# Adaptive-layernorm attention and expert block: attention row maxima 16 steps ahead, routing and late projections re-placed

## The edit

AHEAD goes from 18 to 16. In the lead the V projections, the gate rows and the Q/K projections stand at other steps, Q and K of a late group in two steps rather than one. The second round's transpose moves from turn 0 to turn 1. In the last turns the lag of the V products behind the scores goes from 3 to 2 to 1. At the start VectorE takes the second group's statistics after the sigmoid of `c`. In the expert visits GpSimd gets the last group's `rstd_of` ahead of `scale_last(4)`, and the routing pieces, gate transposes, residuals and norms of both entries stand at other half visits.

```diff
@@ -27,7 +27,7 @@
     ROUNDS = 2 * PAIRS
     STEPS = ROUNDS * KT
-    AHEAD = 18
+    AHEAD = 16
     PARTS = 3
     R0 = 2 * 3 * D
@@ -224,13 +224,21 @@
         TAIL = (STEPS - AHEAD + 2) // 3
 
+        def upto(j, slot):
+
+            lag = LAG if j < TAIL + 2 else 2 if j < TAIL + 4 else 1
+            return min(3 * j - lag + (2 if slot == 0 else 3), STEPS)
+
         def attend_places():
 
-            places, waiting, since = {}, [], 0
+            places, waiting, since, added = {}, [], 0, 0
             for place in range(7 * TURNS):
                 since += 1
                 j, slot = divmod(place, 7)
-                waiting += {0: [3 * j - LAG, 3 * j - LAG + 1], 3: [3 * j - LAG + 2]}.get(slot, [])
+                if slot in (0, 3):
+                    end = upto(j, slot)
+                    waiting += range(added, end)
+                    added = max(added, end)
                 while waiting and (waiting[0] % KT or since >= REST):
                     i = waiting.pop(0)
@@ -537,12 +545,14 @@
             split_weights(3)
             rstd_of(GB, G)
-            weights(4)
+            split_weights(4)
+            rstd_of(GB + 1, G)
+            scale_last(4)
+            weights(5)
             split_rows(GB)
-            rstd_of(GB + 1, G)
-            weights(5)
+            weights(6)
             split_rows(GB + 1)
-            for v in range(6, VISITS):
+            for v in range(7, VISITS):
                 weights(v)
 
@@ -597,16 +607,15 @@
                     upper_part((n + 2) // 2, n % 2)
             modulate(GB, 0, GATE, 0, 1)
+            v_by_heads(0)
             modulate(GB + 1, 0, AV, 0, 1)
             for j in range(2):
                 upper_part(GB, j)
-            v_by_heads(0)
+            v_by_heads(1)
             act.wait_ge(mod_mm, 3)
             nc.scalar.copy(g_raw[:, :, :, :], ps[:, AV, :].rearrange("p (m b e) -> p m b e", m=2, b=B)).then_inc(gates_raw, 1)
-            v_by_heads(1)
             for j in range(2):
                 upper_part(GB + 1, j)
-            v_by_heads(2)
 
             def rows_of_max(u):
@@ -615,6 +624,7 @@
 
             rows_of_max(0)
+            v_by_heads(G - 2)
             v_by_heads(G - 1)
 
@@ -650,7 +660,7 @@
                 if 2 * j < CLUSTERS:
                     exponentials(6 * j, 2)
-                if j == 0:
+                if j == 1:
                     rows_of_max(1)
                 if j == TAIL + 4:
@@ -692,24 +702,23 @@
             act.wait_ge(b12_in, 32)
             hidden1(0, 0)
+            gate_columns(0)
             hidden1(0, 1)
             for s in range(VISITS):
...
                     hidden1(s + 1, 0)
                 hidden2(s, 0)
-                if s == 0:
-                    gate_columns(0)
-                if s == 2:
-                    modulate(GB, G, free_bank(GB), 3, 4)
+                if s == 5:
+                    route_exponent(1)
+                if s == 7:
+                    gate_columns(1)
                 if s + 1 < VISITS:
                     hidden1(s + 1, 1)
                 hidden2(s, 1)
+                if s == 2:
+                    modulate(GB, G, free_bank(GB), 3, 4)
                 if s == 3:
                     modulate(GB + 1, G, free_bank(GB + 1), 3, 4)
-                if s == 4:
-                    route_exponent(1)
-                if s == 6:
-                    gate_columns(1)
                 if s == NX + BEHIND:
                     sums_out(0)
@@ -775,9 +784,8 @@
                                         ALU.subtract).then_inc(rdy, 1)
 
-            for g in range(GB):
-                dve.wait_ge(x_in[g], 16)
-                ln_stats(x_sb, g)
+            dve.wait_ge(x_in[0], 16)
+            ln_stats(x_sb, 0)
 
             dve.wait_ge(exp_c, 1)
@@ -791,6 +799,8 @@
                 nc.vector.tensor_scalar(modT1[:, m, :], modT[:, m, :], 1.0, None, ALU.add).then_inc(mod_rdy, 1)
 
+            dve.wait_ge(x_in[1], 16)
+            ln_stats(x_sb, 1)
             ln_norm(x_sb, 0, 0)
             modulation(slice(0, 2), 1, GATE)
@@ -926,27 +936,26 @@
                     weigh(s - 1, 0)
                 if s == 0:
+                    reciprocals(GB + 1)
                     residual(GB)
                 if s == 1:
...
                 if s == 2:
                     residual(GB + 1)
-                if s == 3:
-                    ln_norm(x2, GB + 1, G)
-                if s == 5:
-                    route_first(1)
+                if s == 6:
+                    route_second(1)
                 if s + 1 < VISITS:
                     split_h1(s + 1, 1)
+                if s == 1:
+                    ln_norm(x2, GB, G)
                 if s >= 1:
                     weigh(s - 1, 1)
-                if s == 0:
-                    reciprocals(GB + 1)
-                if s == 1:
-                    ln_norm(x2, GB, G)
+                if s == 2:
+                    ln_norm(x2, GB + 1, G)
                 if s == 4:
                     route_logits(1)
                 if s == 5:
-                    route_second(1)
+                    route_first(1)
                 if s == NX + BEHIND + 1:
                     add_back(0)
@@ -975,9 +984,10 @@
                 ins.then_inc(xnT_mm, 1)
 
-            def project_qk(g):
+            def project_qk(g, *which):
                 pe.wait_ge(hT_rdy, g + 1)
-                for j, m in enumerate((q_mm, k_mm)):
+                for j in which:
+                    m = (q_mm, k_mm)[j]
                     if g == 2:
                         pe.wait_ge(rest_rdy, 2 + j + 1)
@@ -1018,7 +1028,7 @@
                 xn_transposes(g, 0, g)
             for g in range(GB):
-                project_qk(g)
+                project_qk(g, 0, 1)
             modulation(range(2, 6), 1)
             xn_transposes(GB, 0, GATE)
@@ -1080,26 +1090,29 @@
                     pe.wait_ge(rest_rdy, 2)
                 row_scores(i, 0)
-                if i == 0:
+                if i < 2:
+                    project_v(2 * i)
+                    project_v(2 * i + 1)
+                if i == 2:
                     xn_transposes(GB + 1, 0, AV)
-                if i == 1:
-                    project_qk(GB)
-                if 2 <= i < 4:
-                    project_v(2 * i - 4)
-                    project_v(2 * i - 3)
-                if i == 4:
-                    gate_rows()
-                if 5 <= i < 7:
+                if i in (3, 4):
+                    project_qk(GB, i - 3)
+                if i in (5, 6):
                     project_v(2 * i - 6)
                     project_v(2 * i - 5)
                 if i == 7:
-                    project_qk(GB + 1)
-                if 8 <= i < 16:
-                    project_v(i)
+                    gate_rows()
+                if i in (8, 9):
+                    project_qk(GB + 1, i - 8)
+                if 10 <= i < 14:
+                    project_v(i - 2)
+                if 14 <= i < 16:
+                    project_v(2 * i - 16)
+                    project_v(2 * i - 15)
                 if i == KT + 4:
                     pe.wait_ge(gates_raw, 1)
                     max_transpose(0)
-                if i == 14:
+                if i == 13:
                     value_bias()
             pe.wait_ge(v_rdy, G)
@@ -1239,6 +1252,7 @@
             pe.wait_ge(probs_rdy, 2 * STEPS)
             pe.wait_ge(o_rdy, ROUNDS)
+            gate_transposes(0)
             spread_sums(GB)
             for s in range(VISITS + BEHIND):
@@ -1250,20 +1264,17 @@
                     if (s, j) == (0, 0):
                         project_out(GB)
-                    if (s, j) == (0, 1):
-                        gate_transposes(0)
                     if (s, j) == (1, 0):
                         spread_sums(GB + 1)
                     if (s, j) == (2, 0):
+                        project_out(GB + 1)
                         xn_transposes(GB, G, free_bank(GB))
-                    if (s, j) == (1, 1):
-                        project_out(GB + 1)
                     if (s, j) == (3, 0):
                         xn_transposes(GB + 1, G, free_bank(GB + 1))
...
                         gate(GB)
                         gate(GB + 1)
-                    if (s, j) == (6, 0):
+                    if (s, j) == (7, 0):
                         gate_transposes(1)
                     if (s, j) == (NX + BEHIND, 1):
```

## What the kernel has to compute

```python
h = _layernorm(x) * (1 + ca) + sa
x = x + ga * attention(h)          # softmax(q @ k.T / sqrt(8)) @ v, 16 heads, then w_out, b_out
h = _layernorm(x) * (1 + cb) + sb
probs = softmax(h @ gate_w.T + gate_b)
cw = probs where among the two largest, else 0
for e in range(8):
    f = relu(h @ w1[e] + b1[e])
    f = relu(f @ w2[e] + b2[e])
    out = out + cw[..., e:e+1] * (f @ w3[e] + b3[e])
x = x + gb * out
```

## Where the time went without the edit

| item | value |
|---|---|
| median of three runs | 477.01 us (474.79 to 479.07) |
| profiled execution, its own time | 472.91 us |
| its span | 471.0 us |
| PE, DVE, ACT, POOL busy | 91%, 84%, 76%, 33% |
| `tile_max` on DVE, 128x1024, x256 | 295.9 us busy, mean 1216 ns |
| `probs` on ACT, x341 | 264.9 us busy, mean 808 ns |
| stretch 75 to 300 us: DVE, PE, ACT busy | 220.80, 219.30, 203.76 of 225 us |
| stretch 393 to 399 us: PE busy, granted clock | 6.00 of 6 us, 0.57 |
| stretch 399 to 415 us: PE busy, granted clock | 12.35 of 16 us, 1.00 |
| one product pair of L1039 and the maximum that waits for it | start 206.18 us, start 206.82 us |

### Profiler output for the unedited kernel

How to read it: one execution, slowest core, us unless ns; L and a number is a source line. 1 busy time by engine, 2 the same in 40 slices (tenths; PEclk the granted TensorE clock), 3 DMA queues, 4 the chain that set the end, 5 groups by cost and what they waited for, 6 DMA issues and landing times.

```text
span 471.0 us, 9850 instructions
## 1 busy us (share of the span) xinstructions
PE 427.7 (91%) x3598; PEld 168.2 (36%) x3598; DVE 393.9 (84%) x523; ACT 358.1 (76%) x552; POOL 155.9 (33%) x318
## 2 busy tenths in 40 slices
PE   2798699999999999999999999999999796979996
PEld 1443122222222222222222222222344554656663
DVE  4879499999999999999999999999765573767474
ACT  1552598989999899898998989899687663648682
POOL 5805867221323121412121212121153234615330
PEclk9986599999999999999999999999999897989999
DMA  6134003113122132230321312200000331326433
GB/s 152 27 45 65 2 6 38 22 25 37 17 32 27 21 37 38 27 53 9 38 40 25 38 17 31 34 12 5 5 5 8 108 122 49 123 64 181 122 132 97
DMA packets 26298, 22.77 MB, mean 48 GB/s; under 512 B 8788, under 2 KB 21114, under 8 KB 26250
## 3 DMA queue, kind: packets, MB, share of 16 engines
q1 hardware_dynamic: 23434, 21.12, 22.1%
q0 software_dynamic: 2528, 0.43, 0.6%
q10 hardware_dynamic: 288, 0.59, 0.5%
HBM read 13.33 MB, written 1.11 MB: 31 GB/s over the span
## 4 chain that ended last, share of the span: by engine, by line
DVE 51%; PE 35%; POOL 5%; issue 4%; ACT 2%; DMA 1%; SPq 0%; ACTq 0%; POOLq 0%
DVE tile_max L754 45%; PE ps L1071 6%; PE ps L1170 5%; PE ps L1146 4%; PE ps L1156 4%; PE ps L1057 4%; PE ps L1039 3%; PE ps L985 2%; DMA x_sb<-in_L_attn_qkv_dram 1%; PE ps L975 1%; DVE neg_max L761 1%; PE ps L1121 1%; PE ps L1113 1%; PE ps L1167 1%; DVE xn L747 1%
## 5 line engine op out<-in xcount | busy, mean ns | idle before, releaser
L754 DVE TENSOR_REDUCE tile_max<-ps 128x2 f32<-128x1024 f32 x256 | 295.9, 1216 | 13.5 <-PE ps L1039 13.5
L637 ACT ACTIVATE probs<-ps 128x1024 f32<-128x1024 f32 x341 | 264.9, 808 | 38.5 <-PE ps L1057 33.1
L1071 PE MATMUL ps<-probs,VS 128*9 128x256 f32 x2048 | 143.3, 383 | 0.0
L1057 PE MATMUL ps<-QS,KS 51*128 51x512 bf16 x512 | 135.8, 386 | 2.6 <-DVE bout_bc L853 1.1
L1039 PE MATMUL ps<-KS,QS 48*128 48x512 bf16 x512 | 121.4, 393 | 10.1 <-DVE tile_max L754 3.9
L1071 PEld LDWEIGHTS ps<-probs,VS 128*9 128x9 f32 x2048 | 39.5, 89 | 79.3 <-issue 51.2
L431 POOL DMA_DIRECT2D QS<-max_rows x64 | 35.6, 558 | 86.7 <-ACT max_rows L615 86.7
L1057 PEld LDWEIGHTS ps<-QS,KS 51*128 51x128 bf16 x512 | 33.8, 94 | 67.1 <-issue 34.5
L1039 PEld LDWEIGHTS ps<-KS,QS 48*128 48x128 bf16 x512 | 25.7, 93 | 75.9 <-DVE tile_max L754 46.1
L816 DVE TENSOR_TENSOR h_parts<-h1T,h_parts 128x512 fp32r<-128x512 f32 x32 | 25.5, 799 | 32.6 <-ACT h_parts L675 32.4
L421 POOL TENSOR_TENSOR max_parts<-neg_max,zeros 128x8 bf16<-128x8 f32 x32 | 6.3, 196 | 124.4 <-DVE neg_max L761 124.4
(11 more groups left out here) (125 smaller groups left out, 335.0 us busy)
## 6 DMA issues: line engine op xcount, KB each, us to landing
q_parts<-cw_rows_dram SPq DMA_DIRECT2D x16, 512.0 KB, 3.8
w<-in_L_ffn_w_dram SPq DMA_DIRECT2D x32, 64.0 KB, 2.3
attnT<-o_sb SPq DMA_DIRECT2D x126, 8.0 KB
KS<-k_parts SPq DMA_DIRECT2D x30, 48.0 KB
QS<-q_parts SPq DMA_DIRECT2D x30, 48.0 KB
x_sb<-in_L_attn_qkv_dram SPq DMA_DIRECT2D x4, 256.0 KB, 5.4
QS<-max_rows POOLq DMA_DIRECT2D x64, 3.0 KB, 2.0
w3s<-in_L_ffn_w_dram SPq DMA_DIRECT2D x16, 64.0 KB, 1.9
```

The costliest lines, as they stand in the source:

```text
L637: nc.scalar.activation(probs[:, first % NH:first % NH + wide, :], ps[:, bank:bank + wide, :], ACT.Exp, scale=SCALE).then_inc(probs_rdy, wide)
L754: nc.vector.tensor_reduce(tile_max[:, (i // KT) % 4, i % KT, :], ps[:, bank:bank + 2, :], AX.X, ALU.max).then_inc(tile_done, 1)
L1057: mm(ps[:, ST0 + h % 3, :], KS[r:r + ROWS, slot, kt * P:(kt + 1) * P], QS[r:r + ROWS, slot, half * HALF:(half + 1) * HALF], start=True, st ...
L1071: ins = mm(ps[c * 32:c * 32 + D + 1, AV, 0:QW], VS[:, 2 * n + a, kt, 0:D + 1], probs[:, (2 * i + a) % NH, q * QW:(q + 1) * QW], start=(kt ...
```

## On the chip

Run time went up by 1.2%.

The changed kernel takes 481.31 us (median of four runs, 480.48 to 482.49) against 475.90 us for the kernel before, measured beside it (473.16 to 479.07). The ratio is 1.012, with a 95% interval of 1.0069 to 1.0171: slower by about 1.2%. The forecast was 472 us, with a range of 462 to 480 us.

What follows compares the result with a forecast made beforehand. VectorE was taken to bound the kernel in the attention turns, 220.80 of 225 us busy. The terms summed as 477 - 5 - 11 - 1 + 12 = 472 us, with a range of 462 to 480 us.

Steps and rivals of the forecast that it cites:

- the shorter lead makes the transposes stall it: Steady attention turns: with two steps fewer ahead, VectorE idles 0.8 us at a transpose, twice per three rounds.
- the raw sum: Steady attention turns: the transpose stalls over ten triples of rounds, 16 us before any absorption by existing short gaps.
- Of which existing short gaps absorb about 4. I charge 12 us.: Steady attention turns: of 16 us of transpose stalls, existing short gaps take up about 4, so a loss of 12 us.
- The tail after the last tile gains nothing from AHEAD, as the number of tile maxima is the same.: Tail after the last tile: no gain from the changed AHEAD, so no term for it in the sum.
- With the transpose a turn later and the projections spread, most of that and some shorter gaps of the lead go: about 5 us.: Lead: most of VectorE's 4.54 us idle where the turns begin, and some shorter gaps, go; gain about 5 us.
- The visits: "about 11 us": Expert visits: reordering covers TensorE's idle 4.79 and 4.18 us; gain about 11 us with the clock and earlier first weights.
- The earlier sigmoid and the shrinking lag: "1 us": The earlier sigmoid and the shrinking lag were together to give a gain of 1 us.
- The forecast's way to slower, 482 us: Turns and visits: stalls cost the full 16 us or more, visits give back only 6 us; about 482 us.

## Review

### Why the forecast of 472 us was too low

The main cause of the slower time is the one number AHEAD: 16 instead of 18. With it put back alone the changed kernel took 459.4 us instead of 481.3, and with 16 alone in the old kernel the time went from 477.5 to 496.3 us. The cost is 15 us of VectorE stalls in the attention turns and, in the profiles, 5 to 7 us of tail, the stretch after the last tile maximum. The rest of the change is a gain of 3%, and nearly all of that lies in the expert visits.

- **VectorE bounds the attention turns, and the shorter lead makes the transposes stall it.** Right in mechanism, in how often (twice per three rounds) and nearly in size. A round's maximum reaches TensorE's transpose 1.35 us after its join at the soonest, as GpSimd splits it in between; with 16 ahead TensorE stands waiting for it and only one tile, 1.22 us, is queued for VectorE. 0.8 us per stall was forecast; 0.64 and 0.86 us were read. The turns grew by 15.1 us; 16 us was the raw sum.
- **"Of which existing short gaps absorb about 4. I charge 12 us."** Mis-sized. Nothing of that kind was absorbed: three rounds of attention went from 28.43 to 30.07 us, 1.64 us for the 1.5 us read in two stalls. A gap of 0.35 us per three rounds stayed beside the new ones. The term is 15, not 12. That the stalls are GpSimd's chain was shown by shortening it: with the maximum split in two parts rather than three, at 16 ahead, the chain was 0.57 us shorter, each stall too, and the kernel took 470.0 instead of 481.3 us.
- **"The tail after the last tile gains nothing from AHEAD, as the number of tile maxima is the same."** This is the step that failed most; it put at nothing a term that measured 8.1 us, as the tail grew from 26.4 to 34.5 us. The number of tile maxima is indeed the same, and the tail's products start just as soon, 1.17 us after the last join, the end of the last round of maxima. What changed is how fast TensorE makes them. With 16 the last row products move to the end of the last turn that has any, so key work that used to cover the last tile maxima is already done. TensorE idles 2.80 us before the head sums, the first products of the tail, where it idled 0.60 us; most of 353 to 361 us and of 373 to 380 us then passes at 1.2 GHz (granted clock 0.62 and 0.53), where the old tail has 1.00 throughout. TensorE needs 30.95 us for what took 24.82: 6.1 of the 8.1 us. The other 2.0 us are waits that came with the shrinking lag (below). With 16 alone, without that lag, the tail grew by 7.4 us, all of it slower products. Two profiles with the same order of tail work, with these low stretches and without, differ by 4.7 us. The low clock has a chance part: with 18 ahead it came in one of four profiles, all with 0.6 us of idle TensorE in front; with 17 in the one that was taken, with 1.74 us; with 16 in three of three, with 2.8 us. The timed executions fit: all four of the changed kernel have the mean granted clock of the profiled one, 0.963; of twelve with 18 ahead and the new visits six have 0.977 to 0.981 and took 458.0 to 460.0 us, and six have 0.957 to 0.967 and took 461.5 to 464.8 us. That the idle time brings the low clock is argued from this; it was not tried whether filling that idle alone keeps the clock up.
- **"With the transpose a turn later and the projections spread, most of that and some shorter gaps of the lead go: about 5 us."** Wrong; the lead took 0.55 us more. VectorE's wait of 4.54 us where the turns begin ends when GpSimd is through with the gates. A longer lead is the work with which VectorE fills that wait. With 16 alone the idle time was 7.21 us. With the new lead and 16 it was 5.27 us, since behind the later transpose TensorE first makes two steps of V products (1.90 us at a low clock) before it feeds VectorE. With the new lead and 18 it was 3.37 us, in one gap, and the third join came 2.6 us sooner than in the old kernel; in a second kernel with that lead and 18 it came 1.2 us sooner. So the placements are worth 1.2 to 2.6 us and the 16 takes 1.8 to 3.1 us, single profiles whose first tile maximum alone moves by 1.1 us with the same lead.
- **The visits: "about 11 us".** Right in place and mechanism, too small: 14.6 us in the profiles. The visit changes alone, in the old kernel, gave 460.8 us against 477.5, ratio 0.969. The gaps of 4.79 and 4.18 us went to none and 0.40 us, and from 385 to 399 us the granted clock went from 0.76 to 1.00. The rest came from the first visits, where 23 us held 21.97 us of TensorE work instead of 19.78.
- **The earlier sigmoid and the shrinking lag: "1 us".** The first tile maximum did start earlier, 21.7 against 22.6 us. That is no proof for the sigmoid: with 16 alone in the old kernel it started at 21.5 us. The shrinking lag of the V products behind the scores shortens nothing: with it TensorE waits 1.95 us for ScalarE's exponentials before the last V products, in all four profiles that have it, and in none without. The tail is longer with it by 2.7 us at 18 ahead and full clock, and by 0.7 us at 16 ahead, where the profile without it had the longer stretches at the low clock. In the whole time no difference can be told (ratios to the old kernel of 0.968 with it and 0.972 without, at 18 ahead, with overlapping intervals); what it does there stays open.

The forecast's way to slower, 482 us, gave the right time for partly wrong reasons: it had the visits give back only 6 us, where they gave all and more, and it did not have the tail.

In the profiles the balance is 0.6 + 15.1 + 8.1 - 14.6, about 9.1 us. The medians differ by 5.4 us. The profiled execution of the old kernel, at 472.9 us, is among its fastest and has the full clock in the tail. Of its twenty timed executions beside the experiments, eleven have a mean granted clock of 0.957 or more and took 472.7 to 476.3 us, and nine have 0.950 or less and took 477.5 to 480.6 us. That the slower ones are those with the low clock in the tail fits the 4.7 us, but no profile of one was taken.

The Trainium skill, page "TensorE: Matmul & The Clock Gate", Part 1 on the clock gate, says that the array runs at 1.2 or 2.4 GHz by how busy it has been recently, and that the point at which it goes over to the full rate varies from run to run of one kernel. The traces agree on the two levels: in the changed kernel the granted clock is 0.50 from 355 to 358 us and 1.00 in the turns. On the variation they show a related case, a fall: with 0.61 us of idle just before the head sums in both, one tail went on at a granted clock of 0.57 and the other at 1.00.

### What to carry to other kernels

A lead between two sides of a pipeline is worth nothing above the longest side chain it must cover, and a lot at the point where it no longer does: count how many tiles are queued behind the event that starts the chain, at each place of the schedule, and compare their time with the chain's. Here the chain is 1.35 us, the next tile can start 0.6 us after it, and a tile takes 1.2 us, so two queued tiles (17 ahead) cost nothing in the turns and one (16 ahead) costs 15 us. Look at the end of the pipeline as well: there 17 ahead already left TensorE idle for 1.74 us, and its one profile had the low clock behind it. And time a change of several parts by part: this one held a gain of 3%, nearly all from the new order of work in the expert visits, hidden behind the loss from one constant.

### What the runs showed of the hardware

- Four dependent operations of GpSimd on 128x8 elements take 1.35 us from the start of VectorE's join to the start of TensorE's transpose; each takes 0.20 us and starts 0.28 us after the one before. With two of them it was 0.78 us.
- TensorE's granted clock can fall behind a short pause: in one profile a 2 us stretch with 1.01 us busy, idle for 0.61 us at its end, was followed by 8 us at 0.57. The sixteen small products that come first there took 3.55 us; at full clock they took 2.02 us.
- It can also fall with hardly a pause: in the changed kernel TensorE was busy 7.67 of the 8 us from 365 to 373 us, at a granted clock of 0.98, the last two mostly with gate products of 8 columns; the 7 us from 373 us passed at 0.53.
- VectorE's tile maxima overlap a little when they follow one another: in the kernel before eight in a row took 9.19 us, and one alone takes 1.22 us, so each of the seven that follow costs 0.08 us less. A stall breaks the row: two stalls of 1.50 us in all come to about 1.66 us by this estimate, and three rounds grew by 1.64 us.
